# First loads in smaller parts behind zero matmuls, x transposes inside layer 2's second pair, earlier sums, and steps dealt anew

### Which function is being tuned?

```python
def _layernorm(x, axis=-1, eps=1e-05):
    m = jnp.mean(x, axis=axis, keepdims=True)
    v = jnp.var(x, axis=axis, keepdims=True)
    return (x - m) / jnp.sqrt(v + eps)

# layer 1: x is (2, 512, 512), S = 128, F = 1248, G = 6
approx_up = x @ up_w.T
delta = x @ gate_w.T - local_point
approx_out = approx_up @ local_approx_output.T
for m in range(1, G + 1):
    # |delta|**m * exp(-discount[m-1]), with delta's sign where m is odd;
    # for m > 4 only where |delta| <= 2.5
    ...
    approx_out = approx_out + (dterm * approx_up) @ fuse_weight[:, :, m - 1].T
ffn = (silu(x @ ffn_gate_w.T) * (x @ ffn_up_w.T)) @ ffn_down_w.T
x = _layernorm(x + approx_out + ffn)

# layer 2: H = 1376, every weight quantised to 16 levels (NF4) in blocks of 64
# by the block's largest absolute value, and scaled back
dq1, dq2, dq3 = (nf4_quant_dequant(w) for w in (w1, w2, w3))
x = _layernorm(x + (silu(x @ dq1.T) * (x @ dq2.T)) @ dq3.T)
```

### What does the change do?

- The weights of the first product are stored by chunk of the contraction and loaded in two parts, 256 columns first. Chunk 0 of x is loaded in two halves. All four chunks of x are split in halves of 512 tokens, and the first products take their halves as they come.
- GpSimd sets 384 columns of `level` to zero, and TensorE runs eight matmuls of 256 columns on them ahead of the first product.
- VectorE sums tiles 0 and 1 of layer 1 ahead of the term product and the low part that stood before them.
- ScalarE and VectorE split tiles 4 and 5 ahead of layer 2's first pair. Tiles 6 and 7 are transposed inside the second pair, after the first chunk of its second product, and are split ahead of that pair's SiLU and product.
- The last tile of the output is scaled and shifted on VectorE.
- The steps of the quantisation are dealt anew in `SHARE` (only its first rows are shown).

```diff
--- before
+++ after
@@ -40,10 +40,14 @@
 KEEP_FROM = 5
+PRE0 = 2 * P
+X_PARTS = 2 * DC
 THD = 2.5
 NL = 3
+WARM = 8
 BLOCK = 64
@@ -199,21 +203,21 @@
 SHARE = {
     "scalar": [
-        0, 0, 0, 0, 4, 0, 4, 3, 0, 1, 0, 4, 0, 0, 2, 0, 2, 0, 1, 5, 0, 2, 4, 0, 2, 2, 0, 4, 4, 0, 1, 4, 0, 3,
...
+        0, 0, 0, 4, 0, 4, 2, 0, 2, 0, 3, 0, 0, 3, 0, 2, 0, 1, 4, 0, 3, 2, 0, 3, 3, 0, 2, 4, 0, 2, 3, 0, 3, 0,
...
     "vector": [
-        1, 0, 0, 2, 0, 1, 0, 3, 3, 2, 2, 0, 0, 2, 4, 3, 3, 2, 2, 4, 3, 3, 4, 2, 4, 2, 0, 0, 1, 0, 1, 0, 0, 0,
-        1, 0, 0, 0, 6, 0, 0, 0, 3, 0, 0, 0, 0, 0, 0, 0, 0, 0, 0, 0, 2, 0, 0, 1, 0, 2, 5, 0, 2, 0, 0, 1, 0, 1,
...
+        1, 0, 0, 1, 0, 2, 0, 2, 4, 2, 2, 0, 0, 2, 4, 2, 2, 4, 2, 2, 4, 3, 3, 2, 2, 4, 0, 0, 1, 0, 1, 0, 0, 0,
+        1, 0, 0, 0, 5, 0, 0, 1, 0, 0, 1, 1, 0, 0, 0, 0, 0, 0, 0, 0, 0, 0, 0, 0, 0, 1, 4, 0, 2, 0, 1, 0, 0, 1,
...
     "gpsimd": [
-        0, 4, 7, 1, 2, 0, 6, 6, 4, 6, 8, 4, 4, 2, 0, 0, 0, 0, 0, 1, 1, 3, 0, 0, 0, 0, 0, 0, 0, 2, 0, 0, 0, 0,
-        0, 0, 8, 1, 0, 4, 0, 0, 2, 0, 0, 0, 0, 0, 0, 0, 1, 39, 3, 5, 12, 0, 0, 0, 0, 0, 0, 0, 0, 0, 0, 0, 0,
...
+        0, 4, 6, 2, 2, 0, 6, 4, 6, 6, 6, 4, 2, 4, 0, 0, 0, 0, 1, 2, 0, 2, 0, 0, 0, 0, 0, 0, 0, 1, 0, 0, 0, 0,
+        0, 0, 7, 0, 0, 3, 0, 0, 0, 0, 0, 0, 1, 0, 0, 0, 0, 31, 3, 1, 32, 0, 0, 0, 0, 0, 0, 0, 0, 0, 0, 0, 0,
...
 }
@@ -462,9 +470,7 @@
                 p, n = job_shape(j)
-                if kind == "pre":
-                    src = w_pre
-                elif kind == "in":
+                if kind == "in":
                     src = w_in[:, f * 1024:f * 1024 + n]
@@ -483,8 +489,11 @@
-            load_job(0)
-            for c in range(DC):
+            sp.dma_start(w_raw(0)[:, 0:PRE0], w_pre[:, 0:PRE0]).then_inc(s_pre_raw, 16)
+            sp.dma_start(xT_raw[:, 0, 0:HALF], xT[:, 0, 0:HALF]).then_inc(s_x[0], 16)
+            sp.dma_start(xT_raw[:, 0, HALF:TOK], xT[:, 0, HALF:TOK]).then_inc(s_x0b, 16)
+            sp.dma_start(w_raw(0)[:, PRE0:1024], w_pre[:, PRE0:1024]).then_inc(s_raw[0], 16)
+            for c in range(1, DC):
                 sp.dma_start(xT_raw[:, c, :], xT[:, c, :]).then_inc(s_x[c], 16)
@@ -508,7 +517,10 @@
             for t in range(TT):
-                sp.wait_ge(s_norm, TT + t + 1)
+                if t < TT - 1:
+                    sp.wait_ge(s_norm, TT + t + 1)
+                else:
+                    sp.wait_ge(s_norm_last, 1)
                 sp.dma_start(out[t * P:(t + 1) * P, :], R[:, t, :]).then_inc(s_out, 16)
@@ -592,8 +604,9 @@
                 for t in NORM_GROUPS[g]:
-                    nc.scalar.activation(R[:, t, :], R[:, t, :], ACT.Identity, scale=std[:, 3, t:t + 1],
-                                         bias=std[:, 5, t:t + 1]).then_inc(s_norm, 1)
+                    if (layer, t) != (2, TT - 1):
+                        nc.scalar.activation(R[:, t, :], R[:, t, :], ACT.Identity, scale=std[:, 3, t:t + 1],
+                                             bias=std[:, 5, t:t + 1]).then_inc(s_norm, 1)
@@ -622,10 +635,16 @@
-            split_raw(0)
+            act.wait_ge(s_pre_raw, 16)
+            copy(raw_parts(0)[0][:, 0:PRE0], w_raw(0)[:, 0:PRE0]).then_inc(s_pre_hi, 1)
             for c in range(DC):
-                act.wait_ge(s_x[c], 16)
-                copy(x_hi[:, c, :], xT_raw[:, c, :]).then_inc(s_xh, 1)
+                for a in range(2):
+                    if c == 1 and a == 0:
+                        act.wait_ge(s_raw[0], 16)
+                        copy(raw_parts(0)[0][:, PRE0:1024], w_raw(0)[:, PRE0:1024]).then_inc(s_whi, 1)
+                    ts = slice(a * HALF, (a + 1) * HALF)
+                    act.wait_ge(*((s_x0b, 16) if (c, a) == (0, 1) else (s_x[c], 16)))
+                    copy(x_hi[:, c, ts], xT_raw[:, c, ts]).then_inc(s_xh, 1)
             act.wait_ge(s_line0, 1)
@@ -662,15 +681,18 @@
                         split_nf4((x - 12) // 2)
-            for g in range(1, len(NORM_GROUPS)):
-                root_of_variance(1, g)
-                scale_and_shift(1, g)
+            root_of_variance(1, 1)
+            scale_and_shift(1, 1)
+            root_of_variance(1, 2)
+            scale_and_shift(1, 2)
+            split_x(TILES)
+            split_x(TILES + 1)
             for i, (f, half) in enumerate(PAIRS2):
+                if i == 1:
+                    split_x(TT - 2)
+                    split_x(TT - 1)
                 silu(2, i)
-                if i < 2:
-                    for t in (4 + 2 * i, 5 + 2 * i):
-                        split_x(t)
-                elif i == 2:
+                if i == 2:
                     split_nf4(2)
@@ -840,7 +862,7 @@
                 beside()
-                dve.wait_ge(s_xh, DC + t + 1)
+                dve.wait_ge(s_xh, X_PARTS + t + 1)
                 if t < TILES:
@@ -872,13 +894,20 @@
             v.memset(line0[:], LINES[0][1]).then_inc(s_line0, 1)
-            dve.wait_ge(s_whi, 1)
             hi0, lo0 = raw_parts(0)
-            v.tensor_tensor(lo0, w_raw(0), hi0.bitcast(F32), ALU.subtract).then_inc(s_wlo0, 1)
+            dve.wait_ge(s_pre_hi, 1)
+            v.tensor_tensor(lo0[:, 0:PRE0], w_raw(0)[:, 0:PRE0], hi0[:, 0:PRE0].bitcast(F32),
+                            ALU.subtract).then_inc(s_pre_lo, 1)
             for c in range(DC):
-                dve.wait_ge(s_xh, c + 1)
-                v.tensor_tensor(x_lo[:, c, :], xT_raw[:, c, :], x_hi[:, c, :].bitcast(F32),
-                                ALU.subtract).then_inc(s_xl, 1)
+                for a in range(2):
+                    if c == 1 and a == 0:
+                        dve.wait_ge(s_whi, 1)
+                        v.tensor_tensor(lo0[:, PRE0:1024], w_raw(0)[:, PRE0:1024], hi0[:, PRE0:1024].bitcast(F32),
+                                        ALU.subtract).then_inc(s_wlo0, 1)
+                    ts = slice(a * HALF, (a + 1) * HALF)
+                    dve.wait_ge(s_xh, 2 * c + a + 1)
+                    v.tensor_tensor(x_lo[:, c, ts], xT_raw[:, c, ts], x_hi[:, c, ts].bitcast(F32),
+                                    ALU.subtract).then_inc(s_xl, 1)
             beside()
@@ -904,12 +933,12 @@
                 i, x = divmod(n, len(FIRST_USE))
+                if n == PASS_START[1] - 1:
+                    add_tile(1, 0)
+                    add_tile(1, 1)
                 if n + L_AHEAD < PASS_START[2]:
                     lo_of_term(n + L_AHEAD)
-                if n == PASS_START[1] - 1:
-                    add_tile(1, 0)
-                    add_tile(1, 1)
                 if i == 1:
@@ -930,12 +959,14 @@
                 normalise(1, g)
+            lo_x(TILES)
+            lo_x(TILES + 1)
             for i, (f, half) in enumerate(PAIRS2):
+                if i == 1:
+                    lo_x(TT - 2)
+                    lo_x(TT - 1)
                 gate_times_up(2, i)
-                if i < 2:
-                    for t in (4 + 2 * i, 5 + 2 * i):
-                        lo_x(t)
-                elif i == 2:
+                if i == 2:
                     lo_nf4(2)
@@ -960,6 +991,10 @@
                 normalise(2, g)
+            dve.wait_ge(s_shift, 2 * len(NORM_GROUPS))
+            v.tensor_scalar(R[:, TT - 1, :], R[:, TT - 1, :], std[:, 3, TT - 1:TT], std[:, 5, TT - 1:TT], ALU.mult,
+                            ALU.add).then_inc(s_norm_last, 1)
             beside()
@@ -974,6 +1009,9 @@
                     pool.wait_ge(s_side, s + 1)
+                    if adds(s) == 1:
+                        pool.wait_ge(s_warm, 1)
                     if adds(s) > NL:
@@ -1006,6 +1044,8 @@
+            g.memset(level[:, 0, 0:P + 2 * P], 0.0).then_inc(s_zero, 1)
             for i in range(2 * C1):
@@ -1050,11 +1090,11 @@
-            def project(slot, kind, half, bank, m):
+            def project(slot, kind, half, bank, m, chunks=range(DC)):
                 wh, wl = (in_slot(w, slot, 2 * DC * m).rearrange("p (g c m) -> p g c m", g=2, c=DC)
                 xs = slice(half * HALF, (half + 1) * HALF)
-                for c in range(DC):
+                for c in chunks:
                     last = product(PS[0:m, bank, :], wh[:, kind, c, :], wl[:, kind, c, :], x_hi[:, c, xs],
@@ -1083,9 +1123,16 @@
                         pe.wait_ge(s_h, 2 * C1 + i - 1)
-                    pe.wait_ge(s_xl, DC + (TILES if half == 0 and i < 2 else TT))
+                    pe.wait_ge(s_xl, X_PARTS + (TILES if half == 0 and i < 2 else TT))
                 project(slot, 0, half, bank, m)
-                project(slot, 1, half, bank + 1, m).then_inc(s_pair, 1)
+                if (layer, i) == (2, 1):
+                    project(slot, 1, half, bank + 1, m, range(0, 1))
+                    transpose_x(TT - 2)
+                    transpose_x(TT - 1)
+                    project(slot, 1, half, bank + 1, m, range(1, DC)).then_inc(s_pair, 1)
+                else:
+                    project(slot, 1, half, bank + 1, m).then_inc(s_pair, 1)
@@ -1128,7 +1175,7 @@
                 if t % TILES >= 2:
```

(46 more changed lines are left out.)

### Where does the old version spend its time?

The page is one execution under the profiler, slowest core; times in us unless marked ns, Lnnn a source line. Parts: engine busy times, 40 slices in busy tenths (PEclk is TensorE's granted clock), DMA queues, the critical chain, the costliest instruction groups (busy, mean ns, idle before and its releaser), DMA issues.

```text
span 452.3 us, 5535 instructions
## 1 busy us (share of the span) xinstructions
PE 420.2 (93%) x1892; PEld 343.1 (76%) x1892; DVE 316.7 (70%) x387; ACT 255.4 (56%) x330; POOL 272.5 (60%) x215
## 2 busy tenths in 40 slices
PE   1999999999999989599899599999999999999993
PEld 1888888888778767488788378888888877888882
DVE  3519999979998856997759899999996213214015
ACT  5276767767875663358953957668761113432513
POOL 0068999889999999338992555668850001344340
PEclk9999999999999999799999779999999999999998
DMA  8992110000014242020060000000000000000112
GB/s 266 399 354 90 48 36 24 25 23 23 25 46 139 75 165 61 0 91 4 0 235 16 0 1 1 1 1 0 1 0 1 0 1 0 1 1 0 55 40 93
DMA packets 10587, 26.50 MB, mean 59 GB/s; under 512 B 1440, under 2 KB 1568, under 8 KB 10048
## 3 DMA queue, kind: packets, MB, share of 16 engines
q1 hardware_dynamic: 10560, 26.16, 17.1%
HBM read 24.06 MB, written 2.10 MB: 58 GB/s over the span
## 4 chain that ended last, share of the span: by engine, by line
PE 78%; DVE 7%; issue 5%; ACT 4%; POOL 3%; DMA 1%; ACTq 0%; SPq 0%; DVEq 0%; POOLq 0%
PE PS L1041 25%; PE PS L1043 25%; PE PS L1042 25%; PE PS L1149 2%; DVE PS L743 2%; POOL x_lo L996 2%; DMA h<-xT 1%; ACT x_hi L518 1%; PE PS L1160 1%; POOL l_lo L1007 1%; DVE R L813 1%; POOL level L979 1%; ACT side L518 1%; DVE stats L818 1%; DVE h L789 1%
## 5 line engine op out<-in xcount | busy, mean ns | idle before, releaser
L979 POOL TENSOR_SCALAR level<-side 128x1024 f32<-128x1024 int8 (+2 forms) x119 | 129.6, 1089 | 48.8 <-ACT side L518 30.8
L1041 PE MATMUL PS<-x_hi,w_hi 128*128 128x512 f32 (+1 forms) x352 | 139.8, 397 | 12.4 <-ACT x_hi L518 9.4
L1043 PE MATMUL PS<-x_hi,w_lo 128*128 128x512 f32 (+1 forms) x352 | 138.4, 393 | 0.0
L1042 PE MATMUL PS<-x_lo,w_hi 128*128 128x512 f32 (+1 forms) x352 | 138.3, 393 | 0.0
L743 DVE TENSOR_TENSOR PS<-PS,level 128x1024 f32<-128x1024 f32 (+2 forms) x102 | 121.7, 1193 | 15.5 <-POOL level L979 11.6
L1007 POOL TENSOR_TENSOR l_lo<-h,l_hi 128x512 fp32r<-128x512 f32 (+1 forms) x42 | 56.9, 1362 | 78.9 <-ACT l_hi L518 78.4
L518 ACT ACTIVATE side<-Q 128x1024 int8<-128x1024 f32 (+1 forms) x77 | 78.0, 1049 | 26.9 <-POOL level L979 13.5
L1041 PEld LDWEIGHTS PS<-x_hi,w_hi 128*128 128x128 f32 (+1 forms) x352 | 66.1, 188 | 27.0 <-issue 12.7
L1043 PEld LDWEIGHTS PS<-x_hi,w_lo 128*128 128x128 f32 (+1 forms) x352 | 65.9, 187 | 15.1
L1042 PEld LDWEIGHTS PS<-x_lo,w_hi 128*128 128x128 f32 (+1 forms) x352 | 66.2, 188 | 14.6
L1041 PE MATMUL PS<-x_hi,l_hi 128*128 128x512 f32 x144 | 58.2, 404 | 5.5 <-DVE R L813 4.8
(11 more groups left out here) (68 smaller groups left out, 480.9 us busy)
## 6 DMA issues: line engine op xcount, KB each, us to landing
Q<-w SPq DMA_DIRECT2D x20, 256.0 KB, 9.8
raw<-w_in SPq DMA_DIRECT2D x9, 512.0 KB, 10.5
raw<-w_out SPq DMA_DIRECT2D x14, 256.0 KB, 2.6
raw<-w SPq DMA_DIRECT2D x2, 1376.0 KB, 7.7
h<-xT SPq DMA_DIRECT2D x4, 512.0 KB, 7.0
R<-xN SPq DMA_DIRECT2D x2, 1024.0 KB, 5.2
out<-R SPq DMA_DIRECT2D x8, 256.0 KB, 2.0
raw<-w_fuse SPq DMA_DIRECT2D x7, 256.0 KB, 2.6
```

Of the source, the lines that this page charges most:

```text
L979: g.tensor_scalar(level_of(s), side_of(s), LIMITS[k][1], LIMITS[k][0], ALU.min, ALU.max).then_inc(s_level, 1)
L1041: t_.matmul(dst, a_hi, b_hi, start=start, stop=False)
L1042: t_.matmul(dst, a_hi, b_lo, start=False, stop=False)
L1043: return t_.matmul(dst, a_lo, b_hi, start=False, stop=stop)
```

### How fast was the old version?

| what | value |
|---|---|
| time, median of 3 runs | 456.07 us (456.02 to 456.84) |
| profiled execution, time | 454.09 us |
| profiled execution, span | 452.3 us |
| mean granted TensorE clock | 0.978 |
| TensorE busy | 420.2 us (93%) |
| VectorE busy | 316.7 us (70%) |
| ScalarE busy | 255.4 us (56%) |
| GpSimd busy | 272.5 us (60%) |

### What did the forecast say?

TensorE was taken to bound the kernel, busy 420.2 of 452.3 us. Gains of 3.2, 6.3, 4.0 and 0.6 us make 14.1, less 1.5 for new waits 12.6: 456.07 becomes 443.5 us, within 438.5 to 450.0.

### What happened to the run time?

The changed kernel takes 432.65 us (median of 4 runs, 432.61 to 432.82), and the kernel before took 456.45 us beside it (median of 4, 456.02 to 456.94). The two profiled executions took 454.09 and 432.66 us, with spans of 452.3 and 430.9 us, so the traces can account for 21.4 us. The other 2.4 us lie within the spread of the kernel before, whose runs on three occasions had medians of 456.45, 454.23 and 454.35 us and reached from 452.69 to 456.94 us.

What follows compares the result with a forecast made beforehand.

Steps and rivals of the forecast that it cites:

- Start: Before the first product: half a chunk of x and zero matmuls bring it near 6.7 us at unlowered clock; 3.2 us gained.
- Turn: At the second half of the tokens: VectorE's sums ahead remove nearly all of 4.8 us idle and low clock; 6.3 us gained.
- The named terms: At the turn: nearly all of the 4.8 us idle, some 1.2 us of low clock, and the next stretch as much.
- Layer 2: In layer 2's first pairs: 3 us of 6.1 us idle and 1 us of low clock go; 4.0 us gained.
- End: At the last output tiles: tile 7 scaled on VectorE beside ScalarE's tile 6; 0.6 us gained.
- New waits: On TensorE, once other engines' steps have less time: new waits for operand parts may take back 1.5 us.
- the way to a slower kernel: At many small places: newly dealt steps delay VectorE or GpSimd; ten waits of 1.6 us end near 458 us; slower 0.04.

### Why was the prediction wrong: the steps decided how much of the new order could be used?

The direction was right, the size was not: 12.6 us were forecast, 23.8 us came. The main cause of the outcome is that the new order and the new numbers of quantisation steps work only together. In device time, the changed kernel with the old numbers of steps took 450.89 us and the kernel before with the new numbers alone 445.78 us, where before took 454.23 us on that occasion and both together take 432.65 us. In spans, everything but the numbers saved 2.4 us (452.3 to 449.9), the numbers alone 7.7 us (to 444.6), and both 21.4 us: 11.3 us more than the sum. By the starts of TensorE's products, 5.1 us of this lie in layer 1's two passes and 5.9 us in layer 2's first three pairs. The order puts the instructions that TensorE waits for ahead of other work, and the numbers take quantisation steps out of their way; with either left out, TensorE still waits and then runs at the low clock.

Of the 21.4 us the forecast had 12.6. It gave 5.5 us too little for layer 2, 1.4 us too little for the turn to the second half of the tokens and 0.3 us too little for the start, and 1.0 us too much for the end; and it took off 1.5 us for new waits where 1.1 us more were gained.

Point by point:

- *TensorE bounds the kernel, and only its idle time and low clock can be gained.* This held. From layer 2's fourth pair on to the last product nothing changed, 175.16 us in both; every gain is a wait or a stretch of low clock that went.
- *Start: first product near 6.7 us, 3.2 us gained.* It came at 6.53 us, and 3.5 us were gained by layer 1's first pair. *The later chunks of x arrive faster than TensorE uses them* did not quite hold: it waited 0.31 us for chunk 1. *The zero matmuls keep it from the low clock* held for the first products, whose matmuls start 0.23 us apart from the second on, but no worth of them is shown. Without them the first product starts at 5.72 us, 0.81 us sooner, for the zero matmuls last from 1.21 us until 6.88 us by the record, while the operands are there at 5.75 us. Six matmuls are then slow, and TensorE is still done before chunk 1 is ready; the first pair starts 0.57 us later, all of it because chunk 1 was ready 0.59 us later (first product on it at 10.53 for 9.94 us).
- *Turn: with the sums of tiles 0 and 1 ahead, nearly all of the 4.8 us wait and 2.4 us of low clock go, 6.3 us in all.* 7.74 us were gained: the wait of 4.83 us and 2.9 us behind it. The named terms make up to 7.2 us, so 6.3 us left 0.9 us of wait for which no reason was given, and none was left. Of the 7.74 us, 5.5 are the order's once the new numbers are in: with the two sums put back behind the product and the low part, the changed kernel took 438.47 us, with a wait of 3.6 us. The other 2.2 us are what the new numbers alone bring there (13.21 to 10.97 us).
- *Layer 2: of 6.1 us idle 3 us will go, and 1 us of the low clock, 4.0 us in all.* This is the step that failed. All 6.1 us went and the 3.3 us of slow matmuls and transposes with them: 9.46 us. The term counts only the new order and puts the new numbers of steps at nothing, although it is they that bring the scaling of tiles 6 and 7 forward: it ended 6.97 us after the first pair's start where it had been 11.69 us. Before, three lines of the quantisation on ScalarE and three additions on VectorE ran between that start and the scaling; after, none stands in its way. In all kernels with the new numbers in layer 2 the scaling ended 6.96 to 6.98 us after the start, whatever the order, and with the old numbers and the new order 11.68 us. For the stretch from layer 2's first pair to its fourth, four kernels give the whole picture: 28.36 us before, 28.94 us with the new order and the old numbers, 24.24 us with the new numbers and the old order, 18.90 us with both. With the changed kernel and only layer 1's numbers put back it is 18.90 us as well, so the steps around the pairs are what matters there.
- *End: 0.6 us by scaling tile 7 on VectorE.* Nothing came of it; the end grew by 0.38 us. Scaling in parallel ended the work sooner, as meant (0.81 and 0.55 us side by side, for 1.52 us one after the other), but the store of tile 6 still waits for ScalarE, and both stores are issued from one queue in order. First the rows of the kernel before, then those of the changed one:

```profile
448.37 1.52 ACT L595 ACTIVATE R<-R,std 128x512 f32<-128x512 f32 x2 [1.01 <-DVE std L839]
449.20 1.04 SPq L512 DMA_DIRECT2D out<-R  x2
```

```profile
426.59 0.81 ACT L608 ACTIVATE R<-R,std 128x512 f32<-128x512 f32 x1 [1.01 <-DVE std L861]
426.59 0.55 DVE L996 TENSOR_SCALAR R<-R,std 128x512 f32<-128x512 f32 x1
427.43 0.81 SPq L524 DMA_DIRECT2D out<-R  x2
```

  The first store goes out 0.84 us after the scaling began (426.59 to 427.43), and before it was 0.83 us (448.37 to 449.20). The second goes out 0.3 us sooner than before, but takes 2.3 us to land where it took 2.0 us, so both kernels have their last landing 3.5 us after the scaling began. From that landing to the end of the span it is then 0.7 us for 0.4 us. This is no chance of one execution: from the last product to the end it takes 8.52 to 8.60 us in the six traces with this part of the change and 8.21 and 8.24 us in the two without it. Which part of the change makes SyncE finish later was not tried.
- *New waits may take back 1.5 us.* None was taken back, and 1.1 us more were gained in pass 0 and in the later jobs of pass 1. The danger was real, however: with the old numbers 8.7 us are lost in layer 1's passes, by a wait of 3.5 us for the scaling of the first x tiles, the low clock behind it and smaller waits. The forecast named such waits as the way to a slower kernel, and took the new numbers for a risk alone. They are what prevented it: TensorE reaches the end of the turn 8 us sooner than before even with the old numbers, while the steps take as long as ever, so steps that used to fit before a point no longer do.

The Trainium skill, "PSUM — Partial Sum Buffer", section "Engine vs sequencer instructions", says that the queues of ScalarE, VectorE and GpSimd are strict FIFO. The traces agree: in the kernel before, the splits of tiles 4 and 5, whose input was there at 247.04 us, began at 254.06 us behind ScalarE's other work.

### What carries over to other kernels?

Where engines take side work at fixed points of their programs, a change that lets the main engine arrive sooner and the number of side steps ahead of each point have to be chosen together; forecast neither alone, and count, under both lists, the steps that stand between the moment when a critical instruction's input is ready and that instruction: their number close by decides, and not the total run so far. Price a wait on TensorE with the low clock behind it: 3.6 us of wait cost 5.5 us at the turn, and 3.1 us in two pieces cost 6.3 us in layer 2 of one kernel and 5.3 us in another. Before you credit a warm-up, see whether the engine behind it waits for a load anyway. When two instructions are made parallel ahead of in-order stores, look at what the first store waits for, not at when the last instruction ends.

### What did the runs show of the hardware?

- Two short waits were enough here for the low clock: with layer 2's order undone, TensorE idled for 0.81 us, ran 1.2 us of transposes, idled for 2.3 us, and then ran 13 matmuls at a granted clock of 0.50, that is 1.2 GHz of 2.4. With the new numbers alone nearly the same pair of waits (0.81 and 2.30 us) was followed by six fast matmuls and only then by 8 slow ones. The two stretches of three pairs took 25.22 and 24.24 us. How long the low level lasts thus varies at almost the same waits. The Trainium skill, "TensorE: Matmul & The Clock Gate", Part 1, puts it that "the default state is throttled, and activity releases the throttle"; the run without zero matmuls agrees, with its first six matmuls starting 0.43 us apart or more and later ones 0.23 us. These spacings show the level there; the profile's clock row for 4 to 8 us gives 1.00 all the same.
- The eight zero matmuls of 256 columns show as 16 records and 5.67 us from 1.21 us on, two records for each matmul. Their operands are plain float32 and not the rounded type of the products, whose matmuls show as one record each.
- A wait of 1.34 us and several of under 1 us in passes 0 and 1 of the changed kernel left the granted clock at 1.00.
